# Attention heads taken in pairs of tiles

## The diff under test

Each engine's loop over the tiles of a head goes by two. TensorE does both scores of a pair, the first turn, the pair's extra work, the second turn; before, it was score, turn, score, extra work, turn. The lists of VectorE and ScalarE are put in the order that answers to it. No instruction is added or taken away.

```diff
--- before.py
+++ after.py
@@ -882,28 +882,33 @@
                     last = nc.tensor.matmul(at.ps_post[rows, :], wo[:, h, :], cat[q][:], start=True, stop=True)
                 last.then_inc(mixed, 1)
 
+            def turn(h, i):
+                if i >= 0:
+                    at.pe_turn(pe, h, i, ident)
+                elif h >= 1:
+                    at.pe_turn(pe, h - 1, NT + i, ident)
+
             def unit(h):
                 for q in range(2):
                     pe.wait_ge(y_ready[q], h // 2 + 1)
-                for i in range(NT):
-                    score(h, i, xt, y[h // 2 % 2])
-                    if i == 1 and h >= 2:
+                for i in range(0, NT, 2):
+                    for k in range(2):
+                        score(h, i + k, xt, y[h // 2 % 2])
+                    turn(h, i - LAG)
+                    if i == 0 and h >= 2:
                         head_sum(h - 2, (5, 6, 7))
-                    if i == 3 and h >= 2:
+                    if i == 2 and h >= 2:
                         post(h - 2)
-                    if i == PROJECT_AT and h % 2 == 1 and h < LAST:
-                        pe.wait_ge(at.masked, 8 * h + i)
+                    if i + 1 == PROJECT_AT and h % 2 == 1 and h < LAST:
+                        pe.wait_ge(at.masked, 8 * h + i + 1)
                         project((h + 1) // 2, [at.ps_score[place[(h + 1) // 2, "pair"] % 2][:, c] for c in halves])
-                    if i == 5 and h >= 2:
+                    if i == 4 and h >= 2:
                         mix(h - 2)
-                    if i == 5 and h >= 1:
+                    if i == 4 and h >= 1:
                         head_sum(h - 1, (0, 1))
-                    if i == 7 and h >= 1:
+                    if i == 6 and h >= 1:
                         head_sum(h - 1, (2, 3, 4) if h < LAST else (2, 3, 4, 5, 6, 7))
-                    if i >= LAG:
-                        at.pe_turn(pe, h, i - LAG, ident)
-                    elif h >= 1:
-                        at.pe_turn(pe, h - 1, NT - LAG + i, ident)
+                    turn(h, i + 1 - LAG)
 
             pe.wait_ge(weights.g_ready, 1)
             for q in range(2):
@@ -997,22 +1002,28 @@
                     dve.wait_ge(hout_done, h)
                     nc.vector.tensor_tensor(hout[:], at.ps_post[:], hout[:], ALU.add).then_inc(hout_done, 1)
 
+            def untie(h, i):
+                if i >= 0:
+                    at.dve_untie(dve, h, i)
+                elif h >= 1:
+                    at.dve_untie(dve, h - 1, NT + i)
+
             def unit(h):
-                for i in range(NT):
+                for i in range(0, NT, 2):
                     at.dve_mask_add(dve, h, i, mask[:, i, :], slot(h, i)[:])
-                    if i == PROJECT_AT and h % 2 == 1 and h < LAST:
-                        pair = (h + 1) // 2
-                        copy_y(pair, at.ps_score[place[pair, "pair"] % 2][:, halves[1]])
+                    untie(h, i - LAG)
                     if i >= 1:
                         at.dve_invert(dve, h, i - 1)
                     elif h >= 1:
                         at.dve_invert(dve, h - 1, NT - 1)
-                    if i >= LAG:
-                        at.dve_untie(dve, h, i - LAG)
-                    elif h >= 1:
-                        at.dve_untie(dve, h - 1, NT - LAG + i)
-                    if i == 6 and h >= 2:
+                    at.dve_mask_add(dve, h, i + 1, mask[:, i + 1, :], slot(h, i + 1)[:])
+                    if i + 1 == PROJECT_AT and h % 2 == 1 and h < LAST:
+                        pair = (h + 1) // 2
+                        copy_y(pair, at.ps_score[place[pair, "pair"] % 2][:, halves[1]])
+                    at.dve_invert(dve, h, i)
+                    if i == 4 and h >= 2:
                         accumulate(h - 2)
+                    untie(h, i + 1 - LAG)
 
             dve.wait_ge(xt_turned, 2)
             nc.vector.tensor_copy(xt[:, halves[1]], at.ps_score[0][:, halves[1]]).then_inc(xt_ready, 1)
@@ -1091,25 +1102,34 @@
                     act.wait_ge(mixed, h)
                 nc.scalar.activation(cat[q][:], src, ACT.Prelu, bias=bcol[:, h:h + 1], alpha=0.01).then_inc(cat_done, 1)
 
+            def untie(h, i):
+                if i >= 0:
+                    at.act_untie(act, h, i)
+                elif h >= 1:
+                    at.act_untie(act, h - 1, NT + i)
+
             def unit(h):
-                for i in range(NT):
-                    exp_first = (h >= 2 and i in (1, 5)) or (h >= 1 and i == 7)
-                    if exp_first:
+                for i in range(0, NT, 2):
+                    if i == 2 or h < 2:
+                        untie(h, i - LAG)
                         at.act_exp(act, h, i)
-                    if i == 1 and h >= 2:
-                        copy_sum(h - 2)
-                    if i == PROJECT_AT and h % 2 == 1 and h < LAST:
+                    else:
+                        at.act_exp(act, h, i)
+                        untie(h, i - LAG)
+                    if i + 1 == PROJECT_AT and h % 2 == 1 and h < LAST:
                         pair = (h + 1) // 2
                         copy_y(pair, at.ps_score[place[pair, "pair"] % 2][:, halves[0]])
-                    if i >= LAG:
-                        at.act_untie(act, h, i - LAG)
-                    elif h >= 1:
-                        at.act_untie(act, h - 1, NT - LAG + i)
-                    if i == 3 and h >= 2:
-                        for q in range(2):
-                            leaky(h - 2, q, banks[1 - q])
-                    if not exp_first:
-                        at.act_exp(act, h, i)
+                    if i == 2:
+                        untie(h, i + 1 - LAG)
+                        if h >= 2:
+                            for q in range(2):
+                                leaky(h - 2, q, banks[1 - q])
+                        at.act_exp(act, h, i + 1)
+                    else:
+                        at.act_exp(act, h, i + 1)
+                        if i == 0 and h >= 2:
+                            copy_sum(h - 2)
+                        untie(h, i + 1 - LAG)
 
             nc.scalar.activation(early[:], eps[:], ACT.Exp)
             act.wait_ge(xt_turned, 1)
```

## What the kernel has to compute

```python
def gat_layer(x, graph, W, b):
    h = x @ W
    s = jnp.einsum('bnd,bmd->bnm', h, h) * graph
    s = jnp.where(s == 0.0, NEG_INF, s)
    a = jax.nn.softmax(s, axis=2)
    return jnp.einsum('bnm,bmd->bnd', a, h) + b
heads = jax.vmap(lambda W, b: gat_layer(flow_x, graph, W, b))(Wh, bh)   # 8 heads
x = jax.nn.leaky_relu(cat(heads), negative_slope=0.01)
out = gat_layer(x, graph, W_out, b_out)
```

## The kernel as it stood

| | before |
|---|---|
| median of 3 runs | 443.05 us |
| the profiled execution: its own time | 443.4 us |
| its span on the slowest core | 441.6 us |
| TensorE matmul busy | 387.6 us (88%) |
| VectorE busy | 312.9 us (71%) |
| ScalarE busy | 306.9 us (70%) |
| GpSimd busy | 164.4 us (37%) |
| of the span, 140 to 340 us (nearly all heads): TensorE, VectorE, ScalarE busy | 190.28, 134.72, 134.85 of 200 us |
| granted TensorE clock, 140 to 340 us | 0.98 |
| chain that ended last, by engine | PE 46%, DVE 13%, ACT 6% |

### One profiled run, no edit

How to read it: one execution, slowest core, us unless ns; L and a number is a source line. 1 busy time by engine, 2 the same in 40 slices (tenths; PEclk the granted TensorE clock), 3 DMA queues, 4 the chain that set the end, 5 groups by cost and what they waited for, 6 DMA issues and landing times.

```text
span 441.6 us, 7856 instructions; the slowest of 8 cores (437.3 to 441.6 us)
## 1 busy us (share of the span) xinstructions
PE 387.6 (88%) x3058; PEld 189.9 (43%) x3058; DVE 312.9 (71%) x572; ACT 306.9 (70%) x474; POOL 164.4 (37%) x140
## 2 busy tenths in 40 slices
PE   6874999989895789999999999999997899689684
PEld 5653333333341343444444444444442465356453
DVE  4669778999947599667777767777423865685683
ACT  4567888998833498686768686768543855965783
POOL 3202787899942065343344343444300001000003
PEclk9958799999997799999999999999999999799888
DMA  5780000000000000000000000000000000000001
GB/s 132 228 165 5 1 1 0 0 1 0 0 3 1 0 1 1 1 1 1 2 1 1 0 2 1 1 1 1 0 2 0 2 1 0 1 1 2 0 2 24
DMA packets 9332, 6.56 MB, mean 15 GB/s; under 512 B 7120, under 2 KB 8272, under 8 KB 9296
## 3 DMA queue, kind: packets, MB, share of 16 engines
q1 hardware_dynamic: 9296, 6.07, 5.8%
HBM read 5.81 MB, written 0.26 MB: 14 GB/s over the span
## 4 chain that ended last, share of the span: by engine, by line
PE 46%; DVE 13%; ACT 6%; issue 3%; DVEq 0%; POOL 0%
PE bank L699 11%; PE bank L850 10%; PE bank L672 8%; DVE l_prob L644 6%; PE bank L711 3%; PE bank L1449 3%; DVE l_pt L691 2%; ACT l_prob L1610 2%; ACT l_prob L1616 2%; PE bank L1434 2%; PE bank L882 2%; PE bank L1408 1%; PE bank L910 1%; PE bank L843 1%; PE bank L867 1%
## 5 line engine op out<-in xcount | busy, mean ns | idle before, releaser
L662 POOL TENSOR_SCALAR l_prob<-l_prob,l_rowinv 128x1024 f32<-128x1024 f32 x64 | 71.7, 1121 | 107.7 <-DVE l_rowinv L658 107.6
L651 ACT ACTIVATE l_prob<-l_prob,l_negmax 128x1024 f32<-128x1024 f32 x72 | 83.0, 1152 | 22.3 <-DVE l_negmax L644 21.4
L644 DVE CUSTOM_DVE_ANT_0 l_prob<-bank,mask 128x1024 f32<-128x1024 f32 x72 | 87.7, 1219 | 15.0 <-PE bank L850 14.0
L160 POOL TENSOR_TENSOR l_r<-l_r,l_ex 128x1024 f32<-128x1024 f32 x32 | 75.9, 2393 | 33.2 <-ACT l_ex L532 33.1
L691 DVE COPY l_pt<-bank 128x512 f32<-128x512 f32 x72 | 48.9, 679 | 37.5 <-PE bank L672 37.5
L850 PE MATMUL bank<-y,xt 64*128 64x512 f32 x256 | 71.5, 631 | 1.4 <-DVE y L990 1.0
L672 PEld LDWEIGHTS bank<-ident,l_prob 64*128 64x128 f32 x1152 | 42.8, 138 | 61.1 <-issue 47.0
L684 ACT ACTIVATE l_pt<-bank 128x512 f32<-128x512 f32 x72 | 43.0, 597 | 30.6 <-PE bank L672 29.8
L672 PE MATMUL bank<-ident,l_prob 64*128 64x64 f32 x1152 | 51.1, 227 | 5.8 <-DVE l_pt L691 5.1
L699 PE MATMUL bank<-l_pt,twin 128*64 128x512 f32 x224 | 52.2, 598 | 0.0
L476 DVE TENSOR_TENSOR l_u<-l_r,l_ps_d 128x1024 f32<-128x1024 f32 x32 | 39.0, 1219 | 12.2 <-PE l_ps_d L177 8.8
(11 more groups left out here) (286 smaller groups left out, 553.5 us busy)
## 6 DMA issues: line engine op xcount, KB each, us to landing
pairs<-in_adj_dram SPq DMA_DIRECT2D x4, 1024.0 KB, 12.7
l_ww<-in_L_gnn_Wh_dram SPq DMA_DIRECT2D x2, 256.0 KB, 18.0
x<-in_x_dram SPq DMA_DIRECT2D x1, 256.0 KB, 3.3
l_r<-in_L_gnn_H_dram SPq DMA_DIRECT2D x1, 256.0 KB, 3.8
l_wo<-in_L_gnn_W_out_dram SPq DMA_DIRECT2D x1, 256.0 KB, 16.2
out_dram<-x SPq DMA_DIRECT2D x1, 192.0 KB, 2.3
l_w_in<-in_L_gnn_W_dram SPq DMA_DIRECT2D x2, 32.0 KB, 2.9
l_fcw<-in_L_gnn_fcW_dram SPq DMA_DIRECT2D x2, 32.0 KB, 6.1
```

Of the source, the lines that this page charges most:

```text
L160: nc.gpsimd.tensor_tensor(r[s % 4][:], r[s % 4][:], ex[s % 2][:], ALU.add).then_inc(S["t_done"], 1)
L644: self.nc.vector.tensor_tensor_reduce(out=self.prob[i % 4][:], in0=score, in1=mask, scale=-1.0, scalar=3.0e38, op0=ALU.add, op1=ALU.min, a ...
L651: self.nc.scalar.activation(self.prob[i % 4][:], self.prob[i % 4][:], ACT.Exp, bias=self.negmax[:, c], scale=-1.0, accum_out=self.rowsum[: ...
L662: self.nc.gpsimd.tensor_scalar(self.prob[i % 4][:], self.prob[i % 4][:], self.rowinv[:, i % 4:i % 4 + 1], 1.0, ALU.mult, ALU.mult).then_in ...
```

## Expected

TensorE was taken to bound the attention heads, with hidden waits of 0.8 us in each of six heads, about 5 us. Some 0.4 us a head was to stay, 2.4 us in all, giving 440.6 us, range 436.3 to 445.0.

## On the chip

New time over old: 0.9895, so faster.

The kernel with the change takes 438.13 us (median of 7 runs, 437.1 to 441.27), the kernel before, measured with it, 443.32 us (median of 7). The ratio of the two is 0.9895, with a 95% interval of 0.9862 to 0.9928: 4.65 us less, between 3.2 and 6.1. It is a ratio of means that leaves out one execution of the kernel before (473.71 us), as some executions fall in a slower state whatever the kernel. The profiled execution of the changed kernel took 437.63 us; its slowest core has a span of 435.8 us, 5.8 us under the 441.6 us of before.

The account below looks back on a forecast made before the run.

Parts of the forecast that it names:

- The hidden wait and its price: TensorE's turns one score apart wait about 0.2 us for the single turn buffer, four times a head, about 5 us over six heads.
- Only half of it reaches the end: In the six later heads, VectorE's queue and ScalarE's held-back copy leave some 0.4 of 0.8 us a head, 2.4 us.
- VectorE's list of a pair: Two mask-adds, two copies, two reciprocals take VectorE about 4.2 us, near TensorE's shortest pair of 3.7 us, limiting the gain.
- The first two heads change by nothing: Heads 0 and 1 have few extra works; VectorE bounds them in either order, so their time stays the same.
- strongest way to the other side: Waiting turns in the first two heads and held-back copies lose 0.3 us in each of 8 heads: 445.4 us; slower 0.22.

## Looking back

### Why the prediction was right in direction and range, and too small

**The main cause.** In heads 2 to 7 TensorE's turns (transposes) share one buffer in PSUM, the memory that TensorE writes to, and a turn must wait until ScalarE and VectorE have copied out the turn before. With a single score between two turns that wait was 0.16 us (1.62 us from turn to turn, 1.46 us when the copies move half of their columns), counted as busy time; two scores side by side cover it. From the first three-step sum to the six-step sum of head 7 the work took 132.62 us before and 126.57 us after, 6.05 us less. With the copies halved the same two orders took 127.46 and 125.69 us, so 4.3 of the 6.05 us go with the length of the copies; another 0.5 us is the same wait in head 7, whose copies stayed whole. TensorE's new order alone, beside the old lists of the other engines, gave all of the 6.05 us (126.54 us), and the new lists of the other engines alone gave none (132.64 us).

**The hidden wait and its price: right in sum, wrong for one pair in four.** The prediction said that a turn behind a lone score waits about 0.2 us for the copies, four times in each of six heads, about 5 us. The runs show 4.8 us. But the pairs do not share it evenly. From the second turn of a pair to the second turn of the next (us, read from TensorE's timelines):

| extra work of the pair | in heads 2 to 7 | before | the change | before, copies halved | the change, copies halved |
|---|---|---|---|---|---|
| three steps of the sum | 12 times | 5.89 | 5.63 | 5.68 | 5.63 |
| post product | 4 | 3.91 | 3.88 | 3.73 | 3.72 |
| post product and projection | 2 | 5.06 | 4.84 | 4.84 | 4.84 |
| mix product and two steps, behind post alone | 4 | 6.03 | 5.63 | 5.68 | 5.58 |
| the same, behind post and projection | 2 | 5.99 | 5.63 | 5.73 | 5.64 |

The pair with the post product alone gained 0.03 us. The prediction took that product (about 0.9 us) to be long enough between two turns, but the turn behind it still waits for the copies, 1.07 us from start to start where 0.91 us is enough with halved copies. The pair with the mix product gained most, 0.40 us, because its wait was the longest: 1.75 us from turn to turn, 1.40 us with halved copies. The kernel before, all engines, at that place:

```profile
236.78 1.21 DVE L644 CUSTOM_DVE_ANT_0 l_prob<-bank,mask 128x1024 f32<-128x1024 f32 x1
...
237.99 0.67 DVE L691 COPY l_pt<-bank 128x512 f32<-128x512 f32 x1
...
238.81 0.71 PE L672 MATMUL bank<-ident,l_prob 64*128 64x64 f32 x16 [0.15 <-DVE l_pt L691]
```

There VectorE's copy (L691) also stood behind a mask-add (L644) that ended at 237.99, and the turn came 0.15 us behind the copy's end at 238.66. That the sum came out near the forecast's 5 us is in part luck: what the post pair did not give, this pair gave.

The Trainium skill, on the page Perfetto Trace Analysis, section Optimization Strategy, says that the same gap repeating on the engine that should be saturated can mean too little SBUF or PSUM for the next tile. The wait here is of that kind, a single turn buffer, but hardly a gap showed: in the kernel before, TensorE's idle time ahead of turns that wait for a copy is 0.5 us in all from 180 to 312 us, and the distance between starts (1.62 us against 1.46 with halved copies) gave the rest away.

**Only half of it reaches the end: wrong.** This is the step that failed. The prediction let 0.4 of 0.8 us in each head be lost to ScalarE around the post product, where two leaky activations and two exponentials were to hold back the turn behind mix by 0.7 us, and to VectorE's list of a pair. The changed kernel's timeline, all engines, at that turn:

```profile
193.90 1.27 ACT L1103 ACTIVATE cat<-bank,l_bcol 128x512 f32<-128x512 f32 x2
...
195.04 1.17 ACT L651 ACTIVATE l_prob<-l_prob,l_negmax 128x1024 f32<-128x1024 f32 x1
...
196.17 1.16 ACT L651 ACTIVATE l_prob<-l_prob,l_negmax 128x1024 f32<-128x1024 f32 x1
196.48 1.89 PE L699 MATMUL bank<-l_pt,twin 128*64 128x512 f32 x8
...
197.31 0.60 ACT L684 ACTIVATE l_pt<-bank 128x512 f32<-128x512 f32 x1
...
198.30 0.71 PE L672 MATMUL bank<-ident,l_prob 64*128 64x64 f32 x16
```

The copy is indeed held back behind both leaky activations (L1103) and both exponentials, but it ends at 197.91, 0.39 us ahead of the turn, which TensorE reaches only at 198.30, behind mix and two steps of the sum: these cover the delay. The two exponentials start 1.13 us apart, so reading out the row sum (0.2 us) costs ScalarE nothing between them. VectorE's list was indeed the longer one in the post pair (4.23 us between the first mask-adds of two pairs, 190.60 to 194.83, against TensorE's 3.88 us), but the next pair takes TensorE 5.63 us and VectorE 5.28 us (194.83 to 200.11), which makes the 0.35 us up. Neither took anything from the end: where the prediction let 2.4 us of about 5 arrive, 4.8 us did.

**A gain that the prediction did not have.** Of the 6.05 us, 1.3 us are no wait for a copy as far as these runs show: they stay when the copies are halved, 0.21 us in each head. The table shows where: 0.05 us in each pair with three steps of the sum, 0.10 us in the pair with mix, next to nothing at the post product. TensorE gets through the same matmuls a little faster with the two scores side by side; why it does was not isolated.

**The first two heads change by nothing: wrong, by 1.0 us to the slow side.** They went from 29.84 to 30.88 us. This hides two effects. TensorE's order alone makes them 0.96 us shorter (28.88 us), in the pairs of head 1 that have extra work; a pair without any takes 3.85 us in either order. The new list of ScalarE puts its second copy of a pair behind the pair's second exponential; where no extra work stands between the two turns of a pair, the turn that follows waits for that copy, 2.91 us from turn to turn instead of 2.28. This happens at three turns, one in head 0 and two in head 1. With that copy alone put back ahead of the exponential in these two heads they took 28.95 us, 1.93 us less than in the change. The prediction's strongest way to the other side named this mechanism (held-back copies in the first heads) at 0.3 us in every one of 8 heads; it was there, 1.9 us in the first two heads together, and in no other.

**The sum.** Forecast: 2.4 us less, 440.6 us. Measured: 4.65 us less by the ratio, and by the stages 4.8 us of wait and 1.3 us beside it, less 1.0 us in the first two heads, 5.0 us after rounding. The direction and the range of 436.3 to 445.0 us held; the loss in the first two heads, which the prediction put at nothing, offset most of the gain that it did not have.

### What to carry to other kernels

An engine that is busy in the profile can still wait: compare the distance from start to start of the same operation in two surroundings, and where the later start follows the end of another engine's copy by the same small time (here 0.15 us), there is a wait. Where one buffer is filled and emptied in turns, put enough other work of the bottleneck engine between two fills; that needs no more memory. Here two scores (1.77 us) were enough, one score or one post product (0.9 us) was not. When an order is changed on one engine, try it alone before the lists of the others are changed "to match": here those lists gave nothing and took 2 us.

### What was not expected of the hardware

At the start of the attention layer the granted clock of TensorE falls for some 3 us on some cores, in the kernel before as in the changed one. The stretch from the first score to the first turn, in the kernel before, on the slowest core and on another core (the stretch; its length, the busy times of TensorE's matmuls and weight loads, VectorE, ScalarE and GpSimd; then the granted clock, 0.73 and 1.00; all us but the clock):

```profile
149.03:155.33 6.30, 5.66 (x16) 1.89 (x17) 3.72 (x8) 2.56 (x5) 1.12 (x1) 0.73 0.00 0
```

```profile
148.67:153.89 5.22, 4.25 (x16) 1.35 (x16) 3.82 (x9) 2.49 (x5) 1.12 (x1) 1.00 0.00 0
```

On the slowest core the clock was granted at 1.00 from 146 to 149 us, at 0.50 from 150 to 152 and at 1.00 again from 153 (2.4, 1.2 and 2.4 GHz). The stretch took 1.08 us longer than on the core that kept 1.00. In the changed kernel the slowest core was spared (5.21 us) and another had it (6.32 us at 0.73). It is not the only place: one more core of that run took 26.15 us and not 25.50 from the six-step sum to the first score of the output head, with 0.60 granted from 329.02 to 331.59 us. The difference of the two spans, 5.8 us, so holds 1.1 us that are this fall of the clock and not the change; this is why the times of parts of the layer above were taken from undisturbed cores. TensorE had idled before it in both cases (0.98 us ahead of the first score), so the idle time alone does not tell which core is hit.
